# The end of a feed-forward stage: order of the last two tiles on TensorE and VectorE

### What does this kernel compute?

```python
def fp4_quant_dequant(x):            # blocks of 16 along the last dimension
    scale = jnp.maximum(jnp.max(jnp.abs(xb), axis=-1, keepdims=True) / 6.0, 1e-12)
    idx = jnp.searchsorted(_MID, jnp.abs(xb / scale))
    return (_GRID[idx] * jnp.sign(xb) * scale).reshape(shape)

def fp4_linear(x, w):
    return jnp.einsum('bsk,nk->bsn', fp4_quant_dequant(x), fp4_quant_dequant(w))

gate = fp4_linear(x, w_gate)         # 256 -> 704
y = fp4_linear(x, w_up)              # 256 -> 704
h = jax.nn.silu(gate) * y
return fp4_linear(h, w_down)         # 704 -> 256
...
h = _layernorm(x) * (1 + cb) + sb
x = x + gb * ffn(h)
```

### What does the change do?

In step 34, the last but one of TensorE's loop (TILES is 32), TensorE turns tile 30, then waits until the hidden product of tile 31 is made, turns the unit matrix 30 times into `slot[0]`, whose contents have no reader any more, and turns tile 31 in the same step, ahead of the down products of tile 30. Before, tile 31 was turned in step 35, behind them. VectorE snaps tile 31 in step 34 ahead of the low parts of tile 30, and no longer behind them and the residual addition of tile 29; that addition stays ahead of the snap. The down products of tile 31 go to `acc[:, 0:256]`, the place that projections used, and so no longer wait until those of tile 30 have been read.

```diff
--- before.py
+++ after.py
@@ -228,6 +228,10 @@
         tp = slot[2]
 
         proj = [slot[i][:, 0:D] for i in range(3)] + [acc[:, 0:D]] * (TILES - 3)
+
+        def down_at(i):
+
+            return acc[:, 512:512 + D] if i + 1 < TILES else acc[:, 0:D]
 
         def mix_range(i):
 
@@ -421,6 +425,11 @@
                     mm = pe.matmul(o, a, w, start=(n == 0 and m == 0), stop=(n == len(pairs) - 1 and m == 2))
             return mm
 
+        def idle_turns(o, n):
+
+            for _ in range(n):
+                pe.transpose(o[:, 0:P], ident[:, :], ident[:, :])
+
         def turn_tokens(b, g):
             z = slot[g % 2]
             pe.wait_ge(*normalised(b, g))
@@ -622,9 +631,11 @@
             pe.wait_ge(*hq_low.past(i))
             if i % NT == 0:
                 pe.wait_ge(*wdb_low.past(b))
-            if i:
+            if i == TILES - 1:
+                pe.wait_ge(*x2_made.past(TILES - 1))
+            elif i:
                 pe.wait_ge(*out_made.past(i - 1))
-            products(acc[:, 512:512 + D], [(hqT_lo[:, i % 2, c, :], hqT_hi[:, i % 2, c, :], wdb_lo[b][:, c, :],
+            products(down_at(i), [(hqT_lo[:, i % 2, c, :], hqT_hi[:, i % 2, c, :], wdb_lo[b][:, c, :],
                                             wdb_hi[b][:, c, :]) for c in range(FCH)]).then_inc(down_mm.sem)
 
         def turn_h(i):
@@ -688,8 +699,12 @@
             for i in range(2, TILES + 4):
                 if i <= TILES + 1:
                     turn_x(i - 2)
-                if i >= 4:
+                if 4 <= i <= TILES + 2:
                     turn_h(i - 4)
+                if i == TILES + 2:
+                    pe.wait_ge(*hid_mul.past(TILES - 1))
+                    idle_turns(slot[0], 30)
+                    turn_h(TILES - 1)
                 if i + 1 < TILES:
                     project(i + 1)
                 if i <= TILES + 1:
@@ -1140,7 +1155,7 @@
             dve.wait_ge(*down_mm.past(i))
             if i >= 3:
                 dve.wait_ge(*out_out[i % 3].past(i // 3 - 1))
-            dve.tensor_tensor(outb[:, i % 3, :], x2_r[:, i % 7, :], acc[:, 512:512 + D], ALU.add).then_inc(out_made.sem)
+            dve.tensor_tensor(outb[:, i % 3, :], x2_r[:, i % 7, :], down_at(i), ALU.add).then_inc(out_made.sem)
 
         def split_down_dve(b):
             dve.wait_ge(*wdb_high.past(b))
@@ -1174,7 +1189,7 @@
                     mix_normalise(i)
                 if i <= TILES + 1:
                     low_x(i - 2)
-                if 4 <= i < TILES + 4:
+                if 4 <= i < TILES + 4 and i != TILES + 2:
                     low_h(i - 4)
                 if i >= 5:
                     finish(i - 5)
@@ -1182,6 +1197,8 @@
                     token_moments(i + 1)
                 if i <= TILES + 2:
                     mix_snap(i)
+                if i == TILES + 2:
+                    low_h(i - 4)
                 if i == 3:
                     split_down_dve(0)
                 if i == NT:
```

### Where does the old version spend its time?

The page is one execution under the profiler, slowest core; times in us unless marked ns, Lnnn a source line. Parts: engine busy times, 40 slices in busy tenths (PEclk is TensorE's granted clock), DMA queues, the critical chain, the costliest instruction groups (busy, mean ns, idle before and its releaser), DMA issues.

```text
span 1716.9 us, 37798 instructions
## 1 busy us (share of the span) xinstructions
PE 1655.6 (96%) x15114; PEld 813.1 (47%) x15114; DVE 1591.8 (93%) x1726; ACT 1363.7 (79%) x2488; POOL 621.7 (36%) x1339
## 2 busy tenths in 40 slices
PE   8999999999999999989999999999999989999997
PEld 6643333333333333763333332333333489999997
DVE  7889999999999999779999999999999678888886
ACT  5389999999999999559999999999999633333332
POOL 3023333333333333003633333333333365544442
PEclk9999999999999999999999999999999999999999
DMA  6102111111111112401111111111110422222200
GB/s 228 64 3 64 39 47 32 32 32 40 39 41 40 33 32 62 132 33 47 42 32 32 37 40 38 44 32 32 35 39 21 136 77 74 74 74 77 75 13 19
DMA packets 53018, 89.54 MB, mean 52 GB/s; under 512 B 3298, under 2 KB 34922, under 8 KB 52842
## 3 DMA queue, kind: packets, MB, share of 16 engines
q1 hardware_dynamic: 52426, 86.59, 15.5%
q10 hardware_dynamic: 416, 0.53, 0.1%
HBM read 57.74 MB, written 29.37 MB: 51 GB/s over the span
## 4 chain that ended last, share of the span: by engine, by line
DVE 64%; PE 30%; ACT 3%; issue 2%; POOL 1%; DMA 0%; DVEq 0%; ACTq 0%; POOLq 0%
DVE nm L1043 60%; PE slot L421 9%; PE acc L421 6%; PE acc L582 5%; PE acc L604 5%; ACT e_sb L782 2%; PE slot L638 1%; DVE ost L1056 1%; PE slot L553 1%; DVE v_sb L1004 1%; PE slot L604 1%; PE slot L437 0%; PE acc L615 0%; DVE qs L1110 0%; DVE ost L948 0%
## 5 line engine op out<-in xcount | busy, mean ns | idle before, releaser
L1043 DVE TENSOR_REDUCE nm<-slot 128x1 f32<-128x1024 f32 x1024 | 1166.4, 1215 | 7.5 <-PE slot L553 5.4
L782 ACT ACTIVATE e_sb<-slot,nm 128x1024 f32<-128x1024 f32 x1024 | 1137.4, 1113 | 22.7 <-DVE nm L1043 17.8
L582 PE MATMUL acc<-e_sb,vp 64*64 64x512 f32 x8192 | 1060.6, 594 | 7.0 <-DVE ost L1056 4.7
L553 PE MATMUL slot<-stq,stk 64*64 64x512 f16 x4096 | 411.7, 388 | 21.6 <-ACT e_sb L782 21.6
L553 PEld LDWEIGHTS slot<-stq,stk 64*64 64x64 f16 x4096 | 117.6, 103 | 626.9 <-ACT e_sb L782 589.1
L582 PEld LDWEIGHTS acc<-e_sb,vp 64*64 64x64 f32 x8192 | 283.3, 132 | 188.7 <-issue 74.8
L1259 POOL TENSOR_TENSOR dlt<-nm 128x4 f32<-128x4 f32 x128 | 25.4, 198 | 593.0 <-DVE nm L1043 593.0
L782 ACT ACTIVATION_READ_ACCUMULATOR e_sb<-slot,nm 128x1 f32 x1024 | 199.8, 195 | 0.0
L1250 POOL TENSOR_TENSOR vp<-v_sb,fac 128x512 f32<-128x512 f32 x128 | 133.4, 1042 | 10.1 <-POOL fac L1240 0.2
L1236 POOL TENSOR_TENSOR rtot<-tot,mone 128x4 f32<-128x4 f32 x128 | 131.9, 1030 | 10.0
L1230 POOL TENSOR_TENSOR wsum<-cor,ssum 128x8 f32<-128x8 f32 x128 | 25.9, 202 | 233.5 <-ACT cor L810 233.5
(11 more groups left out here) (168 smaller groups left out, 1759.6 us busy)
## 6 DMA issues: line engine op xcount, KB each, us to landing
stk<-qk_parts SPq DMA_DIRECT2D x128, 128.0 KB
o_heads<-ost SPq DMA_DIRECT2D x64, 256.0 KB, 3.4
v_sb<-o_heads SPq DMA_DIRECT2D x8, 2048.0 KB, 8.2
v_sb<-in_x SPq DMA_DIRECT2D x16, 512.0 KB, 7.7
qk_parts<-e_sb SPq DMA_DIRECT2D x32, 256.0 KB, 2.2
stq<-qk_parts SPq DMA_DIRECT2D x128, 64.0 KB
out<-e_sb SPq DMA_DIRECT2D x32, 128.0 KB, 1.7
v_sb<-in_wgu SPq DMA_DIRECT2D x1, 1408.0 KB, 14.4
```

The lines of the kernel that those rows point to most:

```text
L553: mm = pe.matmul(slot[s][side * VD:(side + 1) * VD, c * 512:(c + 1) * 512], stk[c * 64:c * 64 + 64, h % 2, i * P + side * VD:i * P + (side ...
L582: mm = pe.matmul(acc[half * VD:(half + 1) * VD, c * 512:(c + 1) * 512], vp[rows, g % 3, gi, half, :], e_v[rows, j % ERING, n0:n0 + 512], s ...
L782: act.activation(e_v[:, j % ERING, half * 1024:(half + 1) * 1024], slot[u % 3][:, :], ACT.Exp, bias=nm[:, g % 4, i, half:half + 1], accum_ ...
L1043: dve.tensor_reduce(nm[:, g % 4, i, half:half + 1], slot[u % 3][:, :], AX.X, ALU.max, negate=True).then_inc(maxed.sem)
```

### What were the times without the change?

| | |
|---|---|
| time, median of 3 runs | 1717.92 us (1717.81 to 1721.08) |
| profiled execution, own time | 1718.21 us |
| its span | 1716.9 us |
| PE busy (matmul) | 1655.6 us, 96% |
| VectorE (DVE) busy | 1591.8 us, 93% |
| ScalarE (ACT) busy | 1363.7 us, 79% |
| GpSimd (POOL) busy | 621.7 us, 36% |
| granted TensorE clock, mean | 0.998 |

### What happened to the run time?

Change in run time: -0.2%.

| | before | changed |
|---|---|---|
| time, median | 1720.34 us (13 executions, 1717.79 to 1722.27) | 1715.33 us (13 executions, 1714.56 to 1718.76) |
| ratio changed / before | | 0.998, 95% interval 0.9972 to 0.9988 |
| profiled execution, own time; span | 1718.21 us; 1716.9 us | 1714.56 us; 1713.2 us |
| PE, DVE, ACT, POOL busy | 1655.6, 1591.8, 1363.7, 621.7 us | 1655.1, 1591.4, 1363.5, 622.7 us |

The executions of each kernel fall in groups by the mean clock granted to TensorE over the whole of one: the changed kernel's eight at 1.000 lie between 1714.56 and 1715.61 us (middle 1714.82), its five at 0.998 or 0.999 between 1717.08 and 1718.76, and of the kernel before five lie between 1717.79 and 1718.18 (middle 1717.92) and eight between 1719.48 and 1722.27.

What follows compares the result with a forecast made beforehand. The prediction took the last 15 us, a serial chain, as what the change acts on. Full clock gave 2.9 us; allowing for lower clock, 2.3 us was likeliest, giving 1715.6 us, range 1714.6 to 1718.0.

Steps and rivals of the forecast that it cites:

- only the last 15 us change: End of the kernel: engines stay filled until the last two token tiles; the change acts only on the serial chain after.
- 2.9 us if all ran at full clock: Last two tiles: turns of tile 31 end near 1707.5, 36 products add 4.24 us, ending at 1711.75, 2.9 us earlier.
- the likeliest case: Whole time: a gain of 2.3 us, 0.13%, below 0.2%; within 0.2% was given 0.76, faster by more 0.17.
- the turns may also keep the clock up: TensorE's pause: 30 unit-matrix turns, 3.35 us from 1701.95 to 1705.3, may hold the clock that fell to 0.66 after it.
- the snap would start with the end of the squares: VectorE, tile 31: snap starts once ScalarE's squares are there, at 1703.46 and not at 1704.01.
- the turning of tile 31 would start at 1706.8: TensorE, tile 31: GpSimd's scaling, 1.39 us from 1705.90, ends near 1706.8 rather than 1707.29; the turns come next.
- six turns of tile 31 would take 0.67 us: TensorE, ahead of tile 30's products: six turns cost 0.67 us at the full clock, ending near 1707.5.
- tile 30's products would hide the split of tile 31: TensorE after turning tile 31: tile 30's down products cover the split of tile 31, about 1.8 us.
- part of the 36 might run at the lower clock: Last 36 down products: if part runs at the lower clock, where 18 took 3.43 us, 1 to 2.5 us is lost.
- The strongest way to slower: TensorE's pause: turns don't count as work, 30 take 6.8 us, ending 3 us later, at 1720.9; slower given 0.07.

### Why was the prediction right, and where it was off?

The main cause: the 30 turns of the unit matrix keep TensorE's clock at 2.4 GHz through its last long wait, and the last six turns and 36 products then run at that level. From the start of the last gate and up products to the end of the last down product (the stretch) the kernel before took 19.57 us and the changed one 16.95. Without the turns but with all else of the change it took 19.18 us, the granted clock 0.50 in the 5 us where it is 1.00 with them. With turns alone, 18 in each pause of the old order, it took 17.87 us. So of 2.62 us the turns alone bring 1.70 and the order with its place alone 0.39; together they bring 0.53 more than these two added. Each stretch is one trace, but the executions with the highest mean clock of each kernel stand in the same order: their middle was 1718.03 us for the kernel before, 1717.31 without the turns, 1716.43 with turns alone, 1716.00 with tile 31's products alone put back in the old place, and 1715.09 for the whole change with 43 turns.

Point by point:

- That only the last 15 us change, and a small share of the time, was right. The forecast gain was 2.3 us likeliest and 2.9 us if all ran at full clock; the stretch shows 2.62, and the ratio of whole times is 0.998 (0.9972 to 0.9988). That is at the border of 0.2%, and its interval lies on both sides of it, where I had put the likeliest case at 0.13%.
- That the median of 1715.33 us lies so near the forecast 1715.6 is in part luck. The forecast started from 1717.92 us, a time of the faster group of the kernel before; the faster group of the changed kernel has its middle at 1714.82, 0.8 us below the forecast, and its slower executions raise the median.
- The forecast said only that the turns may also keep the clock up, and put the new order first. The turns are the larger part: 1.70 us of 2.62 with the order left as it was.
- That the snap would start with the end of the squares was right: 8.45 us after the stretch's start instead of 8.97, hence 0.52 us earlier, forecast 0.55. With only VectorE's old order put back, tile 31 was turned 0.51 us later.
- That the turning of tile 31 would start at 1706.8 on the old trace's scale, 11.76 us into the stretch, was right: 11.79.
- That six turns of tile 31 would take 0.67 us was too little: after a rest of 1.6 us the group took 0.87 us, at full clock. The 0.67 was read where turns follow products without a rest and start 0.16 us before the last product ends. The 36 products took 4.29 us, forecast 4.24. These two terms make up the difference between the 2.9 us forecast at full clock and the 2.62 measured.
- That tile 30's products would hide the split of tile 31 was right: VectorE's low parts ended at 1707.53 + 0.96 = 1708.49, and half of the 36 products were over only at about 1708.8.
- That part of the 36 might run at the lower clock, for which I took off 0.6 us, did not show in the profiled execution (clock 1.00 from 1705 to 1710). It did with the snap 0.5 us later, in the single execution of that kernel: 5.78 us for the products. For such a fall the forecast gave a loss of 1 to 2.5 us; without the turns the stretch was 2.23 us longer, of which the products were 1.53.
- The strongest way to slower, turns that do not count as work for the clock, did not come about. The kernel with the turns had a granted clock of 1.00 behind them and the kernel without had 0.50. The Trainium skill, page "TensorE: Matmul & The Clock Gate", section "Part 4: PE-mode transpose", says that the full clock does not engage for transposes, as they do not count as busy time in the same way. The trace does not agree for these turns of float32 data: 30 of them took 3.44 us, 0.11 us each, and the clock behind them was full.

The separate place was worth 0.83 us: with the old place TensorE stood still for 0.59 us between the two tiles and the same products took 0.22 us more. Without the place, the new order has hardly any value once the clock is kept up, 17.78 us against 17.87 for the old order with turns: tile 31 is turned 0.5 us earlier (11.80 against 12.31 us into the stretch), but tile 30's products then stand behind that turn on the path.

What stays open: the middle of the faster group of executions moved from 1717.92 to 1714.82 us, 3.1 us, and the stretch explains 2.62 in the two traces. Where the other 0.5 us lies was not found; the start of the profiled executions alone differs by 0.84 us by the time attention begins, before the change can act. For the wider spread of the whole times two traces show a source that lies ahead of the change. With 43 turns instead of 30, a traced execution of 1719.16 us, 4.1 us above the others at full mean clock, had the granted clock at 0.56 and 0.76 in two stretches of 5 us near 1400 us, behind rests of 1.7 and 0.9 us at the start of the feed-forward stage. That cost 3.0 us, and its end was as fast as the best (16.98 us). The trace of the old order with turns had falls near 750 and near 1396 us. Why equal rests let the clock fall in two traces and not in five was not found.

### What carries over to other kernels?

At the end of a serial tail, price each TensorE burst at both levels of the clock: here the new order with its place was worth 0.39 us with the clock fallen and 0.92 us with it kept, and work without use in the pause was worth more than the reordering (1.70 us). Fill a pause only until the awaited operand comes (30 turns of 0.11 us ended 1.6 us ahead of it, 43 ended 0.2 us ahead and brought nothing more), and give the last tile its own place in PSUM when its products follow at once (0.83 us here). Compare stretches that hold the change, since whole times here carried 3 us of clock falls and 1 us of start from elsewhere.

### What did the runs show of the hardware?

- Turns of the unit matrix in float32 keep TensorE's clock at its full level: 1.00 behind 30 of them and a rest of 1.6 us, against 0.50 behind a rest of 4.9 us without them.
- The clock can fall after TensorE has gone back to work: behind rests of 2.30 us it was still 1.00 and fell 1.0 to 1.1 us into the products; behind one of 2.12 us it fell 1.3 us after the rest. In the rest of 4.94 us it fell within the rest.
- Equal rests do not always have equal effect. After 1.7 and 0.9 us of rest near 1395 us the six turns took 0.87 to 0.88 us in five traces and 1.49 and 1.54 us in two, and the fall cost 3.0 us in the last of these.
- A group of instructions adds more to the chain behind a rest, at full clock too: six turns 0.87 us after 1.62 us of rest and 0.67 us directly behind products, 18 products 2.38 us after 0.34 us of rest and 2.12 us without one. A part of that is overlap, as in a stream the turns start 0.16 us before the product ahead of them ends; and the first product behind a rest took 0.36 us where the others took 0.28.
